# A new order of jobs in the tail of each round of a cross-attention layer

### Which function is being tuned?

```python
def _L0_xattn_ref(q, k, v, Wq, Wk, Wv, Wfc, bfc):
    qh = (q @ Wq.T).reshape(N, S_, HEADS, HEAD_DIM).transpose(0, 2, 1, 3)      # 32 heads of 16
    kh = (k @ Wk.T).reshape(N, S_, GROUPS, HEAD_DIM).transpose(0, 2, 1, 3)     # 8 groups
    vh = (v @ Wv.T).reshape(N, S_, GROUPS, HEAD_DIM).transpose(0, 2, 1, 3)
    kh = jnp.repeat(kh, GROUP_HEADS, axis=1)
    vh = jnp.repeat(vh, GROUP_HEADS, axis=1)
    score = jnp.einsum('bhqd,bhkd->bhqk', qh, kh) / math.sqrt(HEAD_DIM)
    attn = jax.nn.softmax(score, axis=-1)
    out = jnp.einsum('bhqk,bhkd->bhqd', attn, vh)
    out = out.transpose(0, 2, 1, 3).reshape(N, S_, EMBED)
    return out @ Wfc.T + bfc

x = x + jnp.tanh(g_xattn[0]) * _L0_xattn_ref(_layernorm(x, axis=-1), ctx_2048, ctx_2048, ...)
```

### Which lines change?

The list of jobs is put in another order. The merged part takes 8 of the 16 `p1` units. In the tail the first query half comes before the two `otr`, the context projections after them, the second query half before the `xn` transposes and ahead of `fc`, and eight `p1` units stand between these jobs. No job is added or removed, and how far ahead each works stays.

```diff
     maxima, outs = steps("p1", range(UNITS), 1), steps("otr", range(BT), 0)
-    order = merge(units(range(UNITS)) + steps("pv", [UNITS // 2 - 1], 0), maxima[:11], steps("wload", [0], 0), steps("norm", range(3), 3)) \
-        + steps("kv", [0], 2) + maxima[11:12] + outs[:1] + maxima[12:13] + outs[1:] + maxima[13:14] + steps("q", [0], 2) \
-        + maxima[14:] + steps("otr2", [0], 0) + steps("xn", [0], 3) + steps("mtr", [0], 1) + steps("wsum", [0], 0) \
-        + steps("fc", [0], 0) + steps("stats", [0], 0) + steps("q", [1], 2)
+    order = merge(units(range(UNITS)) + steps("pv", [UNITS // 2 - 1], 0), maxima[:8], steps("wload", [0], 0), steps("norm", range(3), 3)) \
+        + steps("q", [0], 2) + maxima[8:9] + outs[:1] + maxima[9:10] + outs[1:] + maxima[10:11] + steps("kv", [0], 2) \
+        + maxima[11:12] + steps("otr2", [0], 0) + maxima[12:14] + steps("q", [1], 2) + maxima[14:] + steps("xn", [0], 3) \
+        + steps("mtr", [0], 1) + steps("wsum", [0], 0) + steps("fc", [0], 0) + steps("stats", [0], 0)
     jobs = Jobs(SLOTS, ("xn", "q", "kv", "p1", "mtr", "s", "otr", "otr2", "fc"), order, BATCH, [0] * SLOTS)
```

### What does the profiler show before the change?

How to read it: one execution, slowest core, us unless ns; L and a number is a source line. 1 busy time by engine, 2 the same in 40 slices (tenths; PEclk the granted TensorE clock), 3 DMA queues, 4 the chain that set the end, 5 groups by cost and what they waited for, 6 DMA issues and landing times. The chain is left out here.

```text
span 1764.6 us, 23090 instructions
## 1 busy us (share of the span) xinstructions
PE 1400.6 (79%) x8945; PEld 918.1 (52%) x8966; DVE 863.7 (49%) x1319; ACT 681.6 (39%) x780; POOL 205.1 (12%) x178
## 2 busy tenths in 40 slices
PE   3488888888644999999467898999899883788975
PEld 3444444543444888888255566556566431333432
DVE  2455556554252344443315444444543514878873
ACT  1054554435312343433000422422331434787783
POOL 0000001000005222320120100100100001212200
PEclk8699999998855999999777999999999896889887
DMA  6332334421314544551362332342233104000000
GB/s 174 97 83 63 67 76 82 83 46 51 124 48 150 172 146 163 179 186 67 127 140 38 78 73 43 69 75 53 58 54 52 20 1 150 0 25 12 12 24 24
DMA packets 103309, 140.48 MB, mean 80 GB/s; under 512 B 63029, under 2 KB 67941, under 8 KB 99385
## 3 DMA queue, kind: packets, MB, share of 16 engines
q1 hardware_dynamic: 96938, 120.34, 26.3%
q0 software_dynamic: 5760, 18.88, 3.7%
q10 hardware_dynamic: 528, 0.09, 0.0%
HBM read 80.32 MB, written 23.07 MB: 59 GB/s over the span
## 5 line engine op out<-in xcount | busy, mean ns | idle before, releaser
L827 DVE TENSOR_REDUCE w_neg_max<-ps 128x4 f32<-128x1024 f32 x128 | 155.1, 1222 | 106.6 <-PE ps L973 106.4
L375 DVE TENSOR_REDUCE c_neg_max<-ps 128x4 f32<-128x1024 f32 x128 | 155.4, 1223 | 50.6 <-PE ps L509 50.0
L896 ACT ACTIVATE w_probs<-ps 128x1024 f32<-128x1024 f32 (+1 forms) x128 | 112.6, 919 | 87.9 <-PE ps L994 85.5
L447 ACT ACTIVATE c_probs<-ps 128x1024 f32<-128x1024 f32 x128 | 124.7, 1035 | 39.1 <-PE ps L527 39.0
L968 PE MATMUL ps<-w_kT,w_qT 50*128 50x256 f32 x512 | 71.7, 364 | 49.3 <-DVE w_neg_max L827 18.9
L509 PE MATMUL ps<-c_kT,c_qT 48*128 48x256 f32 x512 | 63.7, 338 | 54.9 <-DVE c_neg_max L375 39.1
L509 PEld LDWEIGHTS ps<-c_kT,c_qT 48*128 48x128 f32 x512 | 41.6, 201 | 106.1 <-DVE c_neg_max L375 52.4
L968 PEld LDWEIGHTS ps<-w_kT,w_qT 50*128 50x128 f32 x512 | 45.3, 208 | 81.4 <-issue 35.9
L873 ACT ACTIVATE w_q_hi<-ps 128x512 fp32r<-128x512 f32 x16 | 9.6, 598 | 179.9 <-PE ps L935 179.9
L1939 PE MATMUL ps<-f_w,f_xqT 128*128 128x512 bf16 x246 | 75.8, 460 | 1.5 <-issue 1.2
L538 PE MATMUL ps<-c_probs,c_v_tok 128*32 128x512 f32 x512 | 73.9, 652 | 2.3 <-ACT c_probs L447 2.3
(11 more groups left out here) (285 smaller groups left out, 2855.4 us busy)
## 6 DMA issues: line engine op xcount, KB each, us to landing
m_wgu<-in_m_wgu SPq DMA_DIRECT2D x8, 1408.0 KB, 6.1
y_d<-m_y SPq DMA_DIRECT2D x8, 1280.0 KB, 6.3
c_qT<-c_q_hi SPq DMA_DIRECT2D x64, 128.0 KB, 4.6
c_w_raw<-in_f_w SPq DMA_DIRECT2D x8, 1024.0 KB, 6.8
m_w_raw<-in_f_w SPq DMA_DIRECT2D x8, 1024.0 KB, 6.8
w_qT<-w_q_hi SPq DMA_DIRECT2D x256, 32.0 KB, 2.1
m_wd<-in_m_wd SPq DMA_DIRECT2D x8, 768.0 KB, 6.7
c_ctxT<-in_ctxT SPq DMA_DIRECT2D x8, 512.0 KB, 3.8
```

Of the source, the lines that this page charges most:

```text
L375: nc.vector.tensor_reduce(neg_max[:, t, :, 2 * ip:2 * ip + 2, gi], banks(*j).rearrange("p r (i k) -> p r i k", i=2), AX.X, ALU.max, negate ...
L447: nc.scalar.activation(probs[:, n % RING, :, :], banks(*j), ACT.Exp).then_inc(done[jobs.slot(j)], 1)
L827: nc.vector.tensor_reduce(neg_max[:, :, a, gi, qb:qb + 2], banks(*j)[:, :, 0:2 * COLS].rearrange("p r (e k) -> p r e k", e=2), AX.X, ALU.m ...
L896: nc.scalar.activation(probs[:, n % RING, :, 0:cols], banks(*j)[:, :, 0:cols], ACT.Exp).then_inc(done[jobs.slot(j)], 1)
```

### What were the times without the change?

| what | value |
| --- | --- |
| time, median of 3 runs | 1764.81 us (1760.58 to 1772.89) |
| the profiled execution's own time | 1766.38 us |
| its span in the trace | 1764.6 us |
| TensorE matmul busy, whole span | 1400.6 us (79%) |
| VectorE busy | 863.7 us (49%) |
| ScalarE busy | 681.6 us (39%) |
| 180 to 235 us (about one round of the first attention): TensorE, VectorE, ScalarE busy | 49.01, 28.88, 24.87 us of 55 |
| granted TensorE clock, 180 to 235 us | 0.97 |

### What happened to the run time?

The edit hardly moved the run time (+0.46%).

The changed kernel takes 1771.14 us (median of 20 runs, 1761.71 to 1780.18), the kernel before 1763.45 us in the same comparison (20 runs, 1756.52 to 1772.89). The ratio is 1.0046, with a 95% interval of 1.0029 to 1.0063: slower by about 8 us, well under 1%.

The account below looks back on a forecast made before the run. Three PSUM slots, taken in turn with VectorE's reductions and ScalarE's exponentials, were to bound the rounds. Tail +3.2 us, merged stretch -2.4 us: +0.8 us a round, times seven, +5 us, giving 1770 us; range 1750 to 1787 us.

Parts of the forecast that it names:

- the sum: Per full round of the first attention: tail +3.2 us, merged stretch -2.4 us, +0.8 us, times seven, +5 us.
- the merged stretch: Merged attention units of a round: 27 slot uses become 24, shrinking it by 2.43 us to 19.4 us.
- the tail: Part of a round before the merged attention units: grows 3.2 us, from 26.81 to 30 us.
- the pace of 0.81 us a slot use: Old time per PSUM slot use in the merged stretch, assumed to hold after the change.
- the misplaced wait: Start of the merged stretch: first maximum shares the output projection's slot, so VectorE's residual update and statistics come first.
- Three added units: Three maxima added to the tail: about 1.2 us of TensorE.
- The new wait ahead of the transpose of the maxima: In the tail: last two reductions start only after the query half's split, so this transpose waits about 1.3 us.
- the one ahead of the x transposes: In the tail: the second query half hands its slot to the x transposes, a wait of about 0.8 us.
- Seven times 0.8 us: Seven full rounds are reordered, each 0.8 us longer, +5 us in all.
- The output projection just hides the landing: End of the tail: the output projection alone must hide the landing of the maxima, expected to just do so.
- The way to the faster side: Tail +1.2 us, merged stretch about 18.4 us (-3.4 us): -2.2 us a round, 1749 us; faster by over 1% gets 0.17.

### Why was the prediction right?

**The time.** 1770 us was forecast, 5 us more than before, in a range of 1750 to 1787 us, with 0.64 on within 1%. Measured were 1771.14 us and 8 us more. The shape of the sum held: the merged stretch gains less than the tail loses. That the total came so near is partly luck, as the sum lacked a term for the start of about the size of its own result.

**The merged stretch.** It was to shrink from 21.84 to 19.4 us, because 24 instead of 27 jobs share the three PSUM slots. It took 19.15 us, so the pace of 0.81 us a slot use held. The prediction put the first maximum in the slot of the output projection. The jobs take slots by their place in the list modulo three, and with 41 jobs a round it is the second score unit that gets this slot. The trace shows it: a new wait of 1.08 us for the residual update stands ahead of that score unit,

```profile
248.82 0.50 PE L527 MATMUL ps<-c_qT,c_kT 50*128 50x512 f32 x2 [1.08 <-DVE x L402]
```

in place of one of 1.11 us for the query half, so the misplaced wait did not change the sum.

**The tail.** It was to grow by 3.2 us; it grew by 3.65 us (26.81 to 30.46 us with the output projection at full speed). Three added units are 1.3 us of TensorE, and its waits rose from 2.40 to 4.45 us. The new wait ahead of the transpose of the maxima was put at 1.3 us and came at 1.36, the one ahead of the x transposes at 0.8 us and came at 0.88.

**The main cause** of the loss in the rounds is that VectorE's reductions, 1.22 us each, pace the longer tail: eight of them now stand between jobs that take PSUM slots in turn, and with the three added units TensorE's waits for them make the tail 3.65 us longer where the merged stretch gives back 2.69 us. With the eight reductions cut to 0.69 us and every matmul kept, the waits behind them nearly vanished, the round fell from 50.95 to 48.33 us and the kernel took 0.9918 of the time before, where the full reductions take 1.0046. In the traces the longer rounds are 4.2 us of the loss, the later start of the first full round, told below, another 4.1 us, and 1.6 us come back behind the seventh start. With the second query half put back behind the output projection and eight maxima left in the tail, the rounds stayed at 51.27 us: its place alone isn't the cause. The Trainium skill, "VectorE: DVE Perf Modes", in its perf-mode tier table, has `tensor_reduce` at the single rate for every source, so by that rule the instruction has no faster form. The rows agree for float32: from PSUM, 512 elements fewer took 0.53 us off, 1.04 ns an element, and in the last layer reductions from SBUF took 1.22 us for 1024 and 2.28 us for 2048 elements, 1.03 ns each.

**The step that was missed: the first round.** The sum multiplied a round by seven and had no term for the rounds that fill the pipeline. There the output projection doesn't exist yet, and before it was the second query half that hid the landing of the maxima. Moved ahead, it leaves TensorE a wait of 6.58 us where it waited 0.49 and 2.00 us in two traces of before, and the first full round starts 3.5 to 4.7 us later. Against the mean of those traces that is 4.1 of the 6.7 us that the changed kernel is behind by the end of the stretch up to the experts' gather. The wait is shown (6.65 and 6.70 us in two more traces with the same start); its price is not. Those two traces start the first full round at 96.13 and 100.33 us instead of 94.43. With the query half put back, the wait was gone but the start came back by 0.2 us only. With it moved ahead in the order of before, the start came 12 to 13 us later. In both runs the granted clock over 60 to 90 us was lower (0.67 and 0.62) than in the changed kernel (0.84), and why is open.

**Seven times 0.8 us.** At full clock a round costs 0.96 us more (3.65 less 2.69). Only six rounds are full, though: the seventh has no context and query projections, and took 41.51 us against 41.73 and 41.81 us before. In the traces the mean full round is 50.95 us against 49.93 and 50.57 us, so 0.4 to 1.0 us more, because both kernels lose about a microsecond or more to a lowered clock in most rounds. Unused matmuls that filled the changed kernel's two longest waits didn't change that: rounds of 50.72 us, ratio 1.0071.

**"The output projection just hides the landing."** It does, with some 0.3 us to spare by an estimate: 7.26 us from the transpose of the maxima to the next score unit in a round at full clock, against 6.96 us for the landing where nothing hid it. What the prediction didn't see is that this holds only because the reductions hold the transpose back. With eleven maxima merged as before and the query half moved ahead of the x transposes, the DMAs of the maxima queued behind six of the query's, every round waited 2.0 to 2.5 us for them, and the kernel took 1.0093 of the time before. The changed order runs into two limits at nearly the same moment, reductions and the DMA queue, and lifting one leaves the other: with the halved reductions 0.55 us of waiting for the DMA appeared.

**The way to the faster side.** It supposed that the tail's waits stay as they were and the merged stretch comes down to 18.4 us. The stretch did come close (19.15 us); the waits didn't stay. With the reductions of the tail over half of the keys the tail's waits were 1.6 to 2.4 us, the merged stretch fell to 18.5 us in two of six rounds, and the kernel took 1750.97 us: VectorE has to be relieved to get there.

Open are three things. One is why single kernels differ by some microseconds in parts that their order doesn't touch: the run with the query half back took 1782 us, a ratio of 1.0091 where the changed kernel has 1.0046, and only 2 us of that are in its first six rounds. The second is how the clock's share divides between the kernels; one or two traces of each don't settle it. The third is what halved reductions would give in the order of before, which was not run: that the reductions pace the changed tail is shown, that only the changed one gains by the cut is not.

### What carries over to other kernels?

When jobs take turns on few PSUM slots, moving short ones with slow readers between long ones does not hide the readers; count the reader's time in each stretch and the waits in turn before moving. A dense job behind a transfer is often its cover: before it is moved ahead, look at what else hides the landing, in the rounds that fill the pipeline too, and at which DMAs will then stand ahead in the queue. An idle gap filled with unused matmuls is worth nothing if the clock then falls elsewhere, or if the filling costs what the clock gives back.

### What was not expected of the hardware?

The landing of a 16 KB transfer was 2.1 us alone and 3.9 us just behind six of 128 KB on the same queue, and that queue took 3.8 us to issue those six. The clock fell in most rounds of both kernels, in the changed one around the output projection (8.45 to 8.75 us instead of 7.12 in four of six rounds), in the kernel before more often inside the merged stretch (24.1 to 24.5 us in five of the twelve rounds of two traces, instead of 21.8 us at a granted clock of 1.00), and filling waits of 0.88 and 1.36 us moved the place rather than the loss. Filling of 4.3 us a round held the granted clock at 0.99 over 100 to 400 us and cost as much as it gave back. The start of the first full round varied between 94.43 and 100.33 us in three traces whose work up to there is the same.
